# ScalarE rounds the pairs of layer 0, and the seventh chunk is multiplied in two stacked passes

**Trace summary.** How to read it: one execution, slowest core, us unless ns; L and a number is a source line. 1 busy time by engine, 2 the same in 40 slices (tenths; PEclk the granted TensorE clock), 3 DMA queues, 4 the chain that set the end, 5 groups by cost and what they waited for, 6 DMA issues and landing times.

```text
span 660.1 us, 11975 instructions
## 1 busy us (share of the span) xinstructions
PE 625.4 (95%) x2825; PEld 494.2 (75%) x2825; DVE 531.9 (81%) x1198; ACT 500.6 (76%) x1601; POOL 491.0 (74%) x462
## 2 busy tenths in 40 slices
PE   0499799999999999999999999999999999999998
PEld 0167577777879777787879787887879787887767
DVE  1568868988884898989994898989994898989950
ACT  2257768988874798988884798988884798988951
POOL 6758898988888888988888888988888868350000
PEclk9999989999999999999999999999999999999999
DMA  6656440403113040403123040403123040000000
GB/s 213 151 154 215 127 129 4 130 4 79 56 32 104 10 125 3 131 3 97 37 46 89 9 126 3 129 5 89 45 43 91 7 125 2 0 1 0 1 0 1
DMA packets 57087, 43.20 MB, mean 65 GB/s; under 512 B 37269, under 2 KB 40202, under 8 KB 56901
## 3 DMA queue, kind: packets, MB, share of 16 engines
q1 hardware_dynamic: 51467, 40.54, 21.0%
q0 software_dynamic: 5120, 1.29, 2.6%
q10 hardware_dynamic: 442, 0.80, 0.4%
HBM read 40.67 MB, written 1.94 MB: 65 GB/s over the span
## 4 chain that ended last, share of the span: by engine, by line
PE 80%; POOL 12%; issue 4%; DMA 1%; ACTq 1%; DVE 0%; ACT 0%; SPq 0%; POOLq 0%
PE bank L540 19%; PE bank L542 18%; PE bank L541 18%; POOL emb L385 6%; PE g_ps L563 5%; PE g_ps L553 4%; POOL pairs L257 3%; PE x_ps L495 3%; PE x_ps L501 3%; PE x_ps L502 3%; PE x_ps L503 3%; POOL pair_low L424 2%; POOL pair_high L422 1%; PE turn_ps L480 1%; DMA emb<-in_tables,ids_all 1%
## 5 line engine op out<-in xcount | busy, mean ns | idle before, releaser
L698 ACT ACTIVATE terms<-bank,x_tokens 128x128 f32<-128x128 f32 x1472 | 459.6, 510 | 104.4 <-PE bank L542 94.6
L540 PE MATMUL bank<-w_high,x_high 128*128 128x512 f32 (+1 forms) x640 | 274.8, 429 | 1.1 <-DVE x_low L833 1.0
L870 DVE SCALAR_TENSOR_TENSOR chain<-bank,x_tokens,chain 128x128 f32<-128x128 f32 x768 | 218.8, 343 | 37.9 <-PE bank L542 36.5
L542 PE MATMUL bank<-w_high,x_low 128*128 128x512 f32 (+1 forms) x640 | 249.2, 389 | 0.0
L541 PE MATMUL bank<-w_low,x_high 128*128 128x512 f32 (+1 forms) x640 | 248.9, 389 | 0.0
L849 DVE TENSOR_REDUCE x<-terms 128x64 f32<-128x1600 f32 x128 | 231.5, 1809 | 0.4
L540 PEld LDWEIGHTS bank<-w_high,x_high 128*128 128x128 f32 x640 | 120.6, 188 | 35.4 <-issue 5.9
L541 PEld LDWEIGHTS bank<-w_low,x_high 128*128 128x128 f32 x640 | 120.8, 189 | 30.4 <-issue 4.1
L542 PEld LDWEIGHTS bank<-w_high,x_low 128*128 128x128 f32 x640 | 120.2, 188 | 26.0
L385 POOL DMA_INDIRECT emb<-in_tables,ids_block x120 | 115.3, 961 | 31.0 <-issue 27.8
L257 POOL TENSOR_TENSOR pairs<-pairs,firsts 117x512 f32<-117x512 f32 x90 | 116.9, 1300 | 6.3 <-DMA pairs<-x_scratch 5.4
(11 more groups left out here) (61 smaller groups left out, 340.1 us busy)
## 6 DMA issues: line engine op xcount, KB each, us to landing
pairs<-x_scratch SPq DMA_DIRECT2D x93, 234.0 KB
firsts<-x_scratch SPq DMA_DIRECT2D x16, 234.0 KB
w<-in_w SPq DMA_DIRECT2D x4, 624.0 KB, 8.6
fields_twice<-x_scratch SPq DMA_DIRECT2D x32, 78.0 KB
w<-in_w SPq DMA_DIRECT2D x1, 2496.0 KB, 11.3
pairs<-x_scratch SPq DMA_DIRECT2D x31, 78.0 KB
emb<-in_tables,ids_block POOLq DMA_INDIRECT x120, 2.4
x_scratch<-emb SPq DMA_DIRECT2D x16, 72.0 KB, 2.3
```

The source lines that it names most:

```text
L540: nc.tensor.matmul(ps, high, w1_high[:, ws], start=True, stop=False)
L542: nc.tensor.matmul(ps, low, w1_high[:, ws], start=False, stop=True).then_inc(s_y, 1)
L698: ins = nc.scalar.activation(terms[t % 2][:, :, ACT_FIELDS.index(i)], bank[k % RING][:, S * r:S * (r + 1)], ACT.Copy, scale=x0_tokens[t // ...
L870: ins = nc.vector.scalar_tensor_tensor(sums, block_ps, x0_i, b1_row[:, :] if step == 0 else v, ALU.mult, ALU.add)
```

**Old kernel.**

| what | value |
|---|---|
| median of three runs | 662.0 us |
| profiled execution | 661.89 us, span 660.1 us, clock 0.995 |
| busy TensorE / VectorE / ScalarE / GpSimd | 625.4 / 531.9 / 500.6 / 491.0 us |
| window 300 to 350 us, same order | 50.00 / 46.20 / 43.81 / 44.78 us |
| GpSimd product, 117x512 | 1300 ns, 90 times |
| GpSimd rounding, 117x512 | 612 ns, 87 times |
| GpSimd low part, 117x512 | 1294 ns, 87 times |
| GpSimd gather, issue to landing | 2.4 us |
| GpSimd spread | 2346 ns, 15 times |
| ScalarE rounding, 80x512 | 612 ns |

**Task.**

```python
e = jnp.stack([tbl_0[ids[:, 0]], ..., tbl_38[ids[:, 38]]], axis=1)     # 512 x 39 x 16
x0 = xk = e
for idx in range(3):                                                    # 128 outputs per layer
    w = weights[idx].reshape(39, fk, 128)                               # fk = 39, 128, 128
    xk = jnp.einsum('bid,bjd,ijs->bsd', x0, xk, w) + biases[idx][None, :, None]
    outs.append(xk)
z = jnp.sum(jnp.concatenate(outs[1:], axis=1), axis=-1)                 # 512 x 256
h = jnp.concatenate([z, dense_ctx], axis=1)
h = jnp.maximum(h @ W_top1 + b_top1, 0.0)
h = jnp.maximum(h @ W_top2 + b_top2, 0.0)
y = h @ W_top3
```

**Patch.** ScalarE makes the rounded (high) part of the pairs, between its banks; GpSimd keeps the products and the low parts, makes products two chunks ahead, and rounds chunks 3 and 4 of group 1 itself. The seventh chunk holds its 39 distance-19 products twice: 117 rows with pairs, squares, pairs. Its high part is multiplied with one stacked weight tile and its low part with another, in two rounded passes. VectorE makes these two weight tiles at the start, and more small transfers bring them. GpSimd now takes the lists ahead of chunk 0 of a block's first group and not ahead of chunk 3.

```diff
-SPLIT_CHUNKS = (0, 1, 2, 3, 4, 5)
+SPLIT_CHUNKS = tuple(range(CHUNKS))
 SLOTS = 3
+ROUND_AT = ((3, 3), (3, 4), (0, 1), (1, 1), (1, 4), (2, 1), (2, 3))
+OWN = 5
...
+        w0_last = [sb(f"w0_last{r}", [CHUNK_ROWS, S], F32R) for r in range(2)]
...
-            for r, shift in enumerate((SHIFTS - 1, 0)):
-                if mine[r]:
+            for r, shift in enumerate((SHIFTS - 1, 0, SHIFTS - 1)):
+                if mine[r % 2]:
                     eng.dma_start(pairs[g % 2][FIELDS * r:FIELDS * (r + 1), FULL_CHUNKS, :],
                                   x0[shift:shift + FIELDS, :])\
                         .then_inc(s_load[PART_OF_CHUNK[FULL_CHUNKS]][g % 2], 16)
...
-            def split(n, g, c):
-                q, at = n * GROUPS + g, SPLIT_CHUNKS.index(c)
-                slot, k = at % SLOTS, rows_of(c)
-                if at >= SLOTS:
-                    pool.wait_ge(s_chunk, q * CHUNKS + (SPLIT_CHUNKS[at - SLOTS] + 1))
+            def slot_free(n, g, c):
+                q = n * GROUPS + g
+                if c >= SLOTS:
+                    pool.wait_ge(s_chunk, q * CHUNKS + (c - SLOTS + 1))
                 else:
-                    last = max(x for x in range(len(SPLIT_CHUNKS)) if x % SLOTS == slot)
-                    pool.wait_ge(s_chunk, (q - 1) * CHUNKS + (SPLIT_CHUNKS[last] + 1))
-                p = pairs[g % 2][0:k, c, :]
-                pool.wait_ge(s_prod, q * CHUNKS + (c + 1))
+                    last = max(x for x in range(CHUNKS) if x % SLOTS == c)
+                    pool.wait_ge(s_chunk, (q - 1) * CHUNKS + (last + 1))
+            def own_high(n, g, c):
+                slot_free(n, g, c)
+                pool.wait_ge(s_prod, (n * GROUPS + g) * CHUNKS + (c + 1))
                 pool.sem_inc(s_carry_pool, 1)
-                nc.gpsimd.tensor_copy(pair_high[slot][0:k, :], p).then_inc(s_phigh, 1)
-                pool.wait_ge(s_phigh, (q - 1) * len(SPLIT_CHUNKS) + (at + 1))
-                nc.gpsimd.tensor_tensor(pair_low[slot][0:k, :], p, pair_high[slot][0:k, :], ALU.subtract)\
-                    .then_inc(s_plow, 1)
+                nc.gpsimd.tensor_copy(pair_high[c % SLOTS][:, :], pairs[g % 2][:, c, :]).then_inc(s_own, 1)
+                pool.wait_ge(s_own, c - WHOLE + 1)
+            def low(n, g, c):
+                q, k = n * GROUPS + g, rows_of(c)
+                if c == FULL_CHUNKS:
+                    slot_free(n, g, c)
+                    pool.sem_inc(s_carry_pool, 1)
+                    nc.gpsimd.tensor_tensor(pair_low[c % SLOTS][:, :], fields_thrice[g % 2][:, :],
+                                            fields_thrice[g % 2][:, :], ALU.mult).then_inc(s_square, 1)
+                    pool.wait_ge(s_square, q)
+                if not (isinstance(n, int) and n * GROUPS + g == 1 and c < OWN):
+                    pool.wait_ge(s_phigh, (q - 1) * CHUNKS + (c + 1))
+                pool.sem_inc(s_carry_pool, 1)
+                nc.gpsimd.tensor_tensor(pair_low[c % SLOTS][0:k, :], pairs[g % 2][0:k, c, :],
+                                        pair_high[c % SLOTS][0:k, :], ALU.subtract).then_inc(s_plow, 1)
+            pool.sem_inc(s_phigh, OWN)
...
                 products(nc.gpsimd, 0, 1, c)
                 if c < WHOLE:
-                    pool.sem_inc(s_phigh, 1)
                     pool.sem_inc(s_plow, 1)
-                elif c in SPLIT_CHUNKS:
-                    split(0, 1, c)
+                elif c < OWN:
+                    own_high(0, 1, c)
+                    low(0, 1, c)
                 if c == WHOLE:
                     early_gathers(2, range(7, GATHERS))
+            for c in range(OWN, CHUNKS):
+                low(0, 1, c)
             spread_rows(0, 1)
+            for c in range(2):
+                products(nc.gpsimd, 0, 2, c)
             early_gathers(3, range(GATHERS))
...
+                    if g == 2 and more:
+                        lists()
                     for c in range(CHUNKS):
-                        if g == 2 and c == 3 and more:
-                            lists()
-                        products(nc.gpsimd, *group_of(n, g), c)
-                        if c in SPLIT_CHUNKS:
-                            split(*group_of(n, g), c)
-                        gathers({3: range(2), 4: range(2, 5)}.get(c, ()))
-                    spread_rows(*group_of(n, g))
-                    gathers(range(5, GATHERS))
+                        if c + 2 < CHUNKS:
+                            products(nc.gpsimd, *group_of(n, g), c + 2)
+                        low(*group_of(n, g), c)
+                        gathers(range(2 * c, min(2 * c + 2, GATHERS)))
+                        if c == FULL_CHUNKS - 1:
+                            spread_rows(*group_of(n, g))
+                    if more or g + 1 < GROUPS:
+                        for c in range(2):
+                            products(nc.gpsimd, *group_of(n, g + 1), c)
...
-                if c not in SPLIT_CHUNKS or isinstance(n, int) and n * GROUPS + g <= (c < WHOLE):
+                if isinstance(n, int) and n * GROUPS + g <= (c < WHOLE):
                     pe.wait_ge(s_prod, q * CHUNKS + (c + 1))
                     mm = nc.tensor.matmul(x1_ps[:, :], w0_pair[0:k, c, :], pairs[g % 2][0:k, c, :],
                                           start=first, stop=last)
+                elif last:
+                    pe.wait_ge(s_plow, (q - 1) * CHUNKS + (c + 1))
+                    nc.tensor.matmul(x1_ps[:, :], w0_last[0][:, :], pair_high[c % SLOTS][:, :], start=False, stop=False)
+                    mm = nc.tensor.matmul(x1_ps[:, :], w0_last[1][:, :], pair_low[c % SLOTS][:, :],
+                                          start=False, stop=True)
                 else:
-                    at = SPLIT_CHUNKS.index(c)
-                    high, low = (x[at % SLOTS][0:k, :] for x in (pair_high, pair_low))
-                    pe.wait_ge(s_plow, (q - 1) * len(SPLIT_CHUNKS) + (at + 1))
-                    nc.tensor.matmul(x1_ps[:, :], w0_high[0:k, at, :], high, start=first, stop=False)
-                    nc.tensor.matmul(x1_ps[:, :], w0_low[0:k, at, :], high, start=False, stop=False)
-                    mm = nc.tensor.matmul(x1_ps[:, :], w0_high[0:k, at, :], low, start=False, stop=last)
+                    high, low = (x[c % SLOTS][:, :] for x in (pair_high, pair_low))
+                    pe.wait_ge(s_plow, (q - 1) * CHUNKS + (c + 1))
+                    nc.tensor.matmul(x1_ps[:, :], w0_high[:, c, :], high, start=first, stop=False)
+                    nc.tensor.matmul(x1_ps[:, :], w0_low[:, c, :], high, start=False, stop=False)
+                    mm = nc.tensor.matmul(x1_ps[:, :], w0_high[:, c, :], low, start=False, stop=False)
                 mm.then_inc(s_chunk, 1)
...
+            def round_pairs(n, g, c):
+                q = n * GROUPS + g
+                act.wait_ge(s_prod, q * CHUNKS + (c + 1))
+                if c >= SLOTS:
+                    act.wait_ge(s_chunk, q * CHUNKS + (c - SLOTS + 1))
+                else:
+                    last = max(x for x in range(CHUNKS) if x % SLOTS == c)
+                    act.wait_ge(s_chunk, (q - 1) * CHUNKS + (last + 1))
+                nc.scalar.copy(pair_high[c % SLOTS][:, :], pairs[g % 2][:, c, :]).then_inc(s_phigh, 1)
...
+                    starting = isinstance(n, int) and n * TILES + t < 2
+                    for c, at in enumerate(ROUND_AT):
+                        later = c < 2
+                        if at == (tile, q) and not starting and (ahead_by(2) if later else ahead):
+                            round_pairs(*group_of(n, g + 1 + later), c)
...
+            for r, whole in enumerate((w0_pair[:, FULL_CHUNKS, :], whole_last)):
+                nc.vector.tensor_copy(high_last, whole).then_inc(s_last, 1)
+                dve.wait_ge(s_last, 3 * r + 1)
+                nc.vector.tensor_tensor(w0_last[r][:, :], whole, high_last, ALU.subtract).then_inc(s_last, 1)
+                dve.wait_ge(s_last, 3 * r + 2)
+                nc.vector.tensor_copy(w0_last[r][0:LAST_ROWS, :], whole[0:LAST_ROWS, :]).then_inc(s_last, 1)
```

More of the change, by code:

```diff
@@ L68 @@
 PARTS = PART_OF_CHUNK[-1] + 1
-LOAD_DMAS = [sum(1 + 2 * (c == 0) + 2 * (c == FULL_CHUNKS) for c in range(CHUNKS) if PART_OF_CHUNK[c] == part)
+LOAD_DMAS = [sum(1 + 2 * (c == 0) + 3 * (c == FULL_CHUNKS) for c in range(CHUNKS) if PART_OF_CHUNK[c] == part)
              for part in range(PARTS)]
-SPLIT_CHUNKS = (0, 1, 2, 3, 4, 5)
+SPLIT_CHUNKS = tuple(range(CHUNKS))
 SLOTS = 3
+ROUND_AT = ((3, 3), (3, 4), (0, 1), (1, 1), (1, 4), (2, 1), (2, 3))
+OWN = 5
 WHOLE = 3
@@ L125, in dlrm_tower @@
         w0_pair = sb("w0_pair", [CHUNK_ROWS, CHUNKS, S])
-        w0_high = sb("w0_high", [CHUNK_ROWS, len(SPLIT_CHUNKS), S], F32R)
-        w0_low = sb("w0_low", [CHUNK_ROWS, len(SPLIT_CHUNKS), S], F32R)
+        w0_high = sb("w0_high", [CHUNK_ROWS, FULL_CHUNKS, S], F32R)
+        w0_low = sb("w0_low", [CHUNK_ROWS, FULL_CHUNKS, S], F32R)
```

(78 more changed lines are left out.)

**Effect.** The edit cost 1.7% of the run time.

The changed kernel takes 674.05 us (median of 4 runs, 672.83 to 674.21) where the kernel before took 662.07 us beside it. The ratio is 1.0173 with a 95% interval of 1.0159 to 1.0188: slower by 1.7%, and outside my range of 657 to 672 us. The profiled execution took 674.03 us, with a span of 672.0 us.

The account below looks back on a forecast made before the run. TensorE was taken to set the pace from 100 us to 640 us, the other engines fitting beside it. The sum was 662.0 - 5.9 + 1 - 1 + 8 + 1 = 665.1 us, predicted as 665 us, range 657 to 672 us.

Parts of the forecast that it names:

- the start: Group 0, up to the first tile's sum: no term for a delay there; the forecast's 8 us were counted at group 2.
- the cheaper seventh chunk's gain: Seventh chunk on TensorE: 0.39 us saved in each of 15 groups, 5.9 us, all of it on the path.
- the value of the stacked passes: Seventh chunk on TensorE: two rounded passes take 0.47 us where the native product took 0.86 us, saving 0.39 us per group.
- late banks of ScalarE: ScalarE's seven roundings, 4.3 us per group, would fill its idle time; 1 us allowed for late banks in all.
- GpSimd's steady load falls a little: GpSimd per group: loses six roundings, gains a square and a low part; 1 us of smaller waits for it goes.
- the chain at group 2: GpSimd's work and waits ahead of group 2's first low part: about 8 us later than before.
- 1 us of stalls behind: After group 2's late first low part: 1 us more of stalls while GpSimd catches up.
- two more operations for group 1: GpSimd ahead of the ten gathers: 2.6 us more, less 0.8 us for one rounding.
- the waits for ScalarE and for the list of indices: GpSimd near group 2: about 2 us for ScalarE's roundings in tile 2, about 2 us behind the gathers before the lists.
- -5.9 + 1 - 1 + 8 + 1 = +3.1 us: Whole kernel, in order: seventh chunk's saving, late banks, smaller GpSimd waits gone, later group 2, stalls during catch-up.

**Why the prediction was wrong.**

The prediction was 665 us (657 to 672) against a measured 674.05 us. The direction was right, the size was not: it forecast 3 us more and 12 us came. Two of its steps failed: the start, which it put at nothing, and the claim that nearly all of the cheaper seventh chunk's gain would arrive. Delays below are taken at the matmul that sums each of the 64 tiles of 128 columns, against the kernel before.

**The main cause of the slowdown is that the first groups come late, above all on GpSimd.** TensorE waits 12.4 us in one place, group 2's first chunk, where it waited 4.3 us; in tile 4 of 64 the kernel is already 12.8 us behind, and at the last tile it is 11.9 us behind. On top of that, most of the gain of the cheaper seventh chunk is lost again because that chunk waits for GpSimd. With one rounding moved two banks forward, four gathers moved into idle time and two weight tiles made later, the kernel with all of the change's work took 663.0 us (ratio 1.0018, interval 1.0002 to 1.0034) beside a kernel before of 661.44 us. So nearly the whole loss lies in the order and not in the work.

**Wrong: nothing was counted for the start.** The prediction had no term for VectorE's six operations on the new weight tiles, nor for the five more transfers. In the trace after, the first tile comes 4.3 us late, in three parts. VectorE comes to this place 1.05 us later (31.82 against 30.77 us); 0.8 us of that is there already at GpSimd's first gather (4.88 against 4.08 us), and whether the added transfers cause it is not shown, as no kernel was run without them. The six operations take 1.5 us ahead of the first product. And TensorE, which stood 3.07 us there and not 1.01 us, then ran at a granted clock of 0.62 and 0.53 from 36 to 40 us, near the lower level of 1.2 GHz, and took 7.12 us for twelve products and not 5.42 us: 1.7 us. This last part differs between executions. With the same start and only one rounding moved elsewhere, the granted clock was 1.00 and the first tile 2.9 us late; in a second trace of the changed kernel it was 6.2 us late. With the six operations moved behind the products the first tile was 2.25 us late, and the kernel took 672.2 us, no difference that can be told from about 672.8 us, the changed kernel's time by its ratio on the same chip. GpSimd, which waits for TensorE there, carries the late start on to group 2.

**Right: the value of the stacked passes.** The step said that two rounded passes in place of a native product save 0.39 us per group, 5.9 us in all. In the trace after, TensorE gets ahead by 0.39 us at the seventh chunk of group 1 and of each of the last groups, and with the first rounding moved forward the chunk took 0.45 us in place of 0.86 us. By the Trainium skill's page "FP8 and Floating Point Precision", section "TensorE Precision Notes", a true FP32 product takes four passes through the array; the measured 0.86 us against 0.23 us for a rounded pass agrees, nearly four to one.

**Wrong: that the 5.9 us would nearly all arrive.** The prediction set 1 us against it for late banks of ScalarE, and said that GpSimd's steady load falls a little. As loads both fit, though a rounding took 0.70 us on ScalarE and not 0.61 us: with ScalarE rounding six chunks and the seventh a native product again, ScalarE was busy 46 us of 50 us and TensorE 50.00 us. What was missed is a loop. GpSimd's chain from a group's first low part to its seventh is 29.7 us long; TensorE waits for its end, and its next start waits for a rounding that ScalarE makes only behind bank 7 of the group's last tile, which TensorE fills after the seventh chunk. The loop takes 35.3 us, where a group of the kernel before took 35.0 us and could, with the cheaper chunk, take 34.6 us. Between tiles 4 and 64 the changed kernel gained only 0.9 us on the one before. The cheaper chunk should have brought 14 times 0.39 us (5.5 us), and two small waits of before that are gone brought 1.1 and 1.4 us, so about 7 us are lost in this way. With nothing but that rounding moved two banks forward, behind bank 5, the kernel took 668.2 us in place of about 672.8 us on the same chip, and gained 5.3 us over the same tiles. The other 2.7 us did not come back.

**Right in kind, near in size: the chain at group 2.** The prediction gave 8 us, and 1 us of stalls behind. The trace after has a step of 8.9 us between the sums of tiles 3 and 4, and hardly a stall behind it. That the size came so near is partly luck. Of what the 8 us were made of, two more operations for group 1 and a product held; the waits for ScalarE and for the list of indices, put at about 2 us each, were 1.28 and 1.66 us; a rounding of 0.61 us was counted as 0.8 us; and a wait of 1.28 us for group 2's transfers, which was not foreseen, filled the place. With four of the ten gathers moved into GpSimd's idle time, group 2's first low part began 4.4 us earlier and the kernel took 668.8 us, about 4.0 us less. Less than 1 us of the step is the clock: TensorE stood idle from 82.8 us, the granted clock was 0.50 (1.2 GHz) in the stretches from 88 to 100 us, and from its restart at 95.18 us to the sum of tile 4 it took 7.56 us. Before, the clock was at 0.50 from 81 to 87 us, and the same work took 6.85 us from its restart at 83.06 us. The Trainium skill's page "TensorE: Matmul & The Clock Gate", section "What's actually happening", says that the throttled state is the default and activity releases it; the trace agrees, as the clock returned only after matmuls had run again.

**The sum again.** Predicted: -5.9 + 1 - 1 + 8 + 1 = +3.1 us. Measured at the last tile: +4.3 at the start, +8.9 at group 2, -0.4 at the seventh chunk of group 1, and -0.9 from tile 4 on: +11.9 us. The missing term for the start (4.3 us) and the steady gain (1.3 us in place of 5.9 us) make up the whole miss. The first two terms are not independent: in the second trace of the changed kernel they were 6.2 and 7.2 us, and tile 4 was 13.0 us late.

**What to carry to other kernels.**

Where work moves from one engine to another, add up more than the loads: follow one item round all its waits (here rounding, low part, matmul, next rounding) and compare the length of that loop with the period of the bound engine. The loads here all fitted, and still a rounding placed two banks too late cost 4.6 us. A prologue that fills a deeper pipeline is paid once but in full, so count what now stands ahead of the first item in each engine's order, transfers and list waits included.

**What the runs showed of the hardware that was not expected.**

With nearly the same work in group 0, TensorE's clock came out differently. Gaps on TensorE of 0.79 and 2.51 us ahead of its first products left the granted clock at 1.00, and the next twelve products took 5.42 us. A gap of 3.07 us was followed by 7.12 us for them; gaps of 3.33 and 3.38 us by 8.44, 8.39 and 8.35 us. But the length of one gap does not tell it all: in the kernel with all three moves, after gaps of 1.68 us ahead of the products and 1.73 us behind them, the twelve products took 5.42 us, and the granted clock was then 0.82 from 42 to 44 us and 0.50 (1.2 GHz) from 44 to 46 us. In the kernel with only the weight tiles moved, gaps of 0.79 and 2.06 us at the same places left it at 1.00. What decides between these is not shown.

The changed kernel came to tile 1 4.3 us late in one profiled execution and 6.2 us in another, and yet the two were within 0.6 us at the last tile's sum (648.80 and 649.35 us), since GpSimd's wait for the transfers at group 2 took up most of the difference.
